# Edge tiles on GpSimd: relu(a + b) written directly, in place of max(a, -b) with bias rows on TensorE

## The diff under test

GpSimd's tile becomes an add of the pointer b_j and a maximum with zero, so it is relu(a + b_j) like ScalarE's. b is kept with its own sign. The bias that TensorE puts into PSUM is now the same for all neighbours (the centred b2, `bias16`, already there for the first layers). The rows of b_j times W2 go, with their copy by ScalarE, their split by GpSimd, their stores and their loads, and the semaphores around them.

```diff
 # GpSimd
-    last = nc.gpsimd.tensor_scalar(hid[:, h % HR, m, :], ab[:, buf, 0, :], BIG, ab[:, buf, 1, j:j + 1],
-                                   ALU.min, ALU.max)
+    last = nc.gpsimd.tensor_scalar(hid[:, h % HR, m, :], ab[:, buf, 0, :], ab[:, buf, 1, j:j + 1], 0.0,
+                                   ALU.add, ALU.max)
...
-    nc.gpsimd.memset(cb[:, :, :], 0.0).then_inc(s_clear, 1)
-    def bias_high(q): ...   # cast to bf16, subtract
-    def bias_rest(q): ...   # cast to bf16, subtract
...
     for h in range(PER):
         hidden(0, 0, h, True)
     rsqrt(2, LAST)
-    bias_high(LAST - 1)
-    bias_rest(LAST - 1)
-    for h in range(PER, HR):
-        hidden(0, 0, h, True)
-    bias_high(LAST)
-    bias_rest(LAST)
-    for h in range(HR, PIECES):
+    for h in range(PER, PIECES):
         hidden(0, 0, h, True)
 # TensorE
-    def l3_bias(q):         # bias row and nbs times w2n into bank 7
...
-    pe.wait_ge(s_cb[c % CR], (b * (CHUNKS // CR) + c // CR + 1) * 16)
...
-    nc.tensor.matmul(z_of(c, k * BANK, BANK), ones16[:, :],
-                     cb[:, c % CR, k * BANK * P:(k + 1) * BANK * P],
+    nc.tensor.matmul(z_of(c, k * BANK, BANK), ones16[:, :], bias16[:, 1, :, :],
                      start=True, stop=False, skip_group_check=True)
 # ScalarE
-    nc.scalar.activation(by_maker(nbs)[:, :, 0:PJ], of_bank[:, :, 0:PJ], ACT.Copy, scale=-1.0)
-    nc.scalar.activation(by_maker(nbs)[:, :, PJ:J], of_bank[:, :, PJ:J], ACT.Copy).then_inc(s_abe, 1)
-    def l3_bias(q):         # copy of bank 7 to crest
+    copy_bank(bs[:, :, :], 7).then_inc(s_abe, 1)
 # SyncE
-    keep_c(q)               # three stores of split rows per group
-    load_c(b, c, first)     # one load of bias rows per chunk
```

More of the change, by code:

```diff
@@ L49, in graph_layers_kernel @@
     HR = 4
-    CR = 4
-    SPLITS = 3
     AJ = 2
@@ L55, in graph_layers_kernel @@
     HALF = 4
-    BIG = 3.0e38
     with ExitStack() as ctx:
@@ L69, in graph_layers_kernel @@
         a_kept = nc.dram_tensor("a_kept", [GRAPHS, P, P], F32, kind="Internal").ap()
-        nb_kept = nc.dram_tensor("nb_kept", [GRAPHS, P, P], F32, kind="Internal").ap()
-        c_kept = nc.dram_tensor("c_kept", [SPLITS, GRAPHS, P, P], BF16, kind="Internal").ap()
+        b_kept = nc.dram_tensor("b_kept", [GRAPHS, P, P], F32, kind="Internal").ap()
         ident = sb("ident", [P, P])
@@ L86, in graph_layers_kernel @@
         w2c = sb("w2c", [P, P])
-        w2n = sb("w2n", [P, P])
         rowB = sb("rowB", [P, 2, P])
@@ L127, in graph_layers_kernel @@
         ats = sb("ats", [P, G, P])
[L128 to L131, removed]
+        bs = sb("bs", [P, G, P])
         ab = sb("ab", [P, 2, 2, P])
@@ L217, in graph_layers_kernel @@
         s_x3b = sem("residual_ready")
[L219 to L223, removed]
         s_abk = sem("a_and_b_kept")
@@ L226, in graph_layers_kernel @@
         s_sturn = sem("sync_turn")
-        s_clear = sem("edge_bias_cleared")
         s_ab2 = [sem(f"a_and_b_of_graph_loaded{k}") for k in range(2)]
-        s_cb = [sem(f"edge_bias_of_chunk_loaded{k}") for k in range(CR)]
         s_hid = sem("hidden_ready")
@@ L311, in keep_ab @@
                     .then_inc(s_abk, 16)
-                sp.dma_start(nb_kept[bass.ds(q * G, G), :, :].rearrange("g k n -> k g n"), nbs[:, :, :])\
+                sp.dma_start(b_kept[bass.ds(q * G, G), :, :].rearrange("g k n -> k g n"), bs[:, :, :])\
                     .then_inc(s_abk, 16)
[L315 to L319, removed]
             def step(t, on):
                 if on[1]: kept(t + 1)
-                if on[7]: keep_c(t - 7)
                 if on[3]: for_l2(t - 3)
@@ L329, in within @@
             def within(t):
-                return {1: t + 1 < GROUPS, 3: 0 <= t - 3 < GROUPS, 5: t >= 5, 7: t >= 7}
+                return {1: t + 1 < GROUPS, 3: 0 <= t - 3 < GROUPS, 5: t >= 5}
             for_xq(0)
@@ L334, in _ @@
             kept(0)
-            for t in range(8):
+            for t in range(LAGS + 1):
                 step(t, within(t))
-            with sp.Fori(8, GROUPS - 1) as t:
-                step(t, within(8))
+            with sp.Fori(LAGS + 1, GROUPS - 1) as t:
+                step(t, within(LAGS + 1))
             for t in range(GROUPS - 1, GROUPS + 3):
@@ L344, in load_ab @@
                     .then_inc(s_ab2[buf], 16)
-                sp.dma_start(ab[:, buf, 1:2, :], nb_kept[bass.ds(b, 1), :, :].rearrange("g k n -> k g n"))\
+                sp.dma_start(ab[:, buf, 1:2, :], b_kept[bass.ds(b, 1), :, :].rearrange("g k n -> k g n"))\
                     .then_inc(s_ab2[buf], 16)
[L348 to L354, removed]
             def store(b):
@@ L359, in store @@
                              x_all[:, bass.ds(b, 1), :]).then_inc(s_out, 16)
-            sp.wait_ge(s_clear, 1)
             sp.wait_ge(s_abk, 32 * (GROUPS - 2))
@@ L364, in _ @@
                 load_ab(b, b)
-            sp.wait_ge(s_cst, 16 * SPLITS * (GROUPS - 4))
-            for c in range(CR):
-                load_c(0, c, True)
             keep_ab(GROUPS - 2)
-            keep_c(GROUPS - 4)
-            keep_c(GROUPS - 3)
-            keep_c(GROUPS - 2)
             keep_ab(GROUPS - 1)
-            keep_c(GROUPS - 1)
-            for c in range(CR, CHUNKS):
-                load_c(0, c, True)
             sp.wait_ge(s_abk, 32 * GROUPS)
-            sp.wait_ge(s_cst, 16 * SPLITS * GROUPS)
-            for c in range(CHUNKS):
-                load_c(1, c, False)
             with sp.Fori(1, GRAPHS // 2) as h:
@@ L387, in _ @@
                     load_ab(b, k)
-                    for c in range(CHUNKS):
-                        load_c(b, c, False)
                     store(b - 2)
@@ L484, in l2_support @@
                 pe.wait_ge(s_x2e, q + 1)
-                free(pe, s_ce, q - 1)
+                free(pe, s_abe, q - 1)
                 for g in range(G):
@@ L513, in l3_inputs @@
                     .then_inc(s_ab, 1)
-            def l3_bias(q):
[L516 to L522, removed]
             def layers(t, on):
@@ L537, in layers @@
                 if on[3]: l1_x2T(t - 3)
-                if on[5]: l3_bias(t - 5)
                 if on[1]: l0_x1T(t - 1)
@@ L568, in _ @@
             l3_inputs(LAST)
-            l3_bias(LAST)
-            pe.wait_ge(s_ce, GROUPS)
+            pe.wait_ge(s_abe, GROUPS)
             edge_chunks(0, range(1, CHUNKS), True)
@@ L662, in l2_x3T @@
                 copy_bank(x3T[:, :, :], 6).then_inc(s_x3e, 1)
-            def by_maker(t):
-                return t[:, :, :].rearrange("p g (c j) -> p (g c) j", j=J)
             def l3_inputs(q):
-                of_bank = bank[7][:, :].rearrange("p (c j) -> p c j", j=J)
                 act.wait_ge(s_ab, q + 1)
@@ L671, in l3_inputs @@
                 nc.scalar.activation(ats[:, :, :], graphs_of(6), ACT.Identity, bias=e_b1_sb[:, 0:1])
-                nc.scalar.activation(by_maker(nbs)[:, :, 0:PJ], of_bank[:, :, 0:PJ], ACT.Copy, scale=-1.0)
-                nc.scalar.activation(by_maker(nbs)[:, :, PJ:J], of_bank[:, :, PJ:J], ACT.Copy).then_inc(s_abe, 1)
-            def l3_bias(q):
-                act.wait_ge(s_c, q + 1)
-                act.wait_ge(s_c16, q)
-                copy_bank(crest[:, 0, :, :], 7).then_inc(s_ce, 1)
+                copy_bank(bs[:, :, :], 7).then_inc(s_abe, 1)
             def layers(t, on):
@@ L830, in layers @@
                 if on[5]: rsqrt(2, t - 5)
-                if not isinstance(t, int) or t > LAGS: bias_high(t - LAGS - 1)
                 if on[3]: l1_residual(t - 3)
@@ L836, in layers @@
                 if on[0]: degree(t)
-                if not isinstance(t, int) or t > LAGS: bias_rest(t - LAGS - 1)
             run_layers(pool, layers)
@@ L910, in _ @@
             step(nc.vector.tensor_scalar(w2c[:, :], e_w2_sb[:, :], mean_c[:, 0:1], None, ALU.subtract))
-            step(nc.vector.tensor_scalar(w2n[:, :], w2c[:, :], -1.0, None, ALU.mult))
             step(nc.vector.tensor_scalar(rowB[:, 1, :], rowB[:, 1, :], mean_c[:, 1:2], None, ALU.subtract))
@@ L921, in _ @@
                                                rowH[row, k, t, :].unsqueeze(1).to_broadcast([1, BANK, P])))
[L922 to L927, removed]
             dve.wait_ge(s_set, 6)
```

## The program it belongs to

```python
hi = jnp.einsum('bsh,hk->bsk', x, W1[:H])
hj = jnp.einsum('bsh,hk->bsk', x, W1[H:])
h = jax.nn.relu(hi[:, :, None, :] + hj[:, None, :, :] + b1)
y = jnp.einsum('bijk,kl->bijl', h, W2) + b2
y = _layernorm(y, gamma, beta)
out = jnp.einsum('bij,bijh->bih', adj, y)
```

## Where the time went without the edit

| | before |
|---|---|
| median of 3 runs | 2935.89 us (2927.4 to 2939.18) |
| profiled execution, own time | 2926.47 us |
| span in its profile | 2924.6 us |
| busy: TensorE matmul / weight load | 2636.2 / 2403.7 us |
| busy: VectorE | 2644.2 us |
| busy: ScalarE | 2790.5 us |
| busy: GpSimd | 2716.0 us |
| chain that ended last | GpSimd 74% (line 847: 73%), "issue" 12%, ScalarE 7%, TensorE 4% |
| HBM traffic | 35.78 MB read, 18.87 MB written |

### One profiled run, no edit

The page is one execution under the profiler, slowest core; times in us unless marked ns, Lnnn a source line. Parts: engine busy times, 40 slices in busy tenths (PEclk is TensorE's granted clock), DMA queues, the critical chain, the costliest instruction groups (busy, mean ns, idle before and its releaser), DMA issues.

```text
span 2924.6 us, 101287 instructions
## 1 busy us (share of the span) xinstructions
PE 2636.2 (90%) x20130; PEld 2403.7 (82%) x20130; DVE 2644.2 (90%) x10517; ACT 2790.5 (95%) x18627; POOL 2716.0 (93%) x7515
## 2 busy tenths in 40 slices
PE   5888699999999999999999999999999999999997
PEld 4776488888888888888888888888888888888887
DVE  4878389999999999999999999999999999999998
ACT  3888599999999999999999999999999999999998
POOL 2556599999999999999999999999999999999998
PEclk9999899999999999999999999999999999999999
DMA  3343200000000000000000000000000000000000
GB/s 95 111 123 104 61 18 8 5 8 8 8 8 8 5 8 8 8 8 8 6 7 8 8 8 8 7 6 8 8 8 8 8 6 8 8 8 8 8 5 7
DMA packets 117243, 56.31 MB, mean 19 GB/s; under 512 B 32064, under 2 KB 115520, under 8 KB 117056
## 3 DMA queue, kind: packets, MB, share of 16 engines
q1 hardware_dynamic: 117056, 54.69, 6.9%
HBM read 35.78 MB, written 18.87 MB: 19 GB/s over the span
## 4 chain that ended last, share of the span: by engine, by line
POOL 74%; issue 12%; ACT 7%; PE 4%; DVE 1%; POOLq 1%; DMA 0%; SPq 0%; ACTq 0%; DVEq 0%
POOL hid L847 73%; ACT y L588 2%; ACT junk L722 1%; PE psum L400 1%; POOL fin L853 1%; ACT att L625 1%; PE psum L487 1%; DVE acc L1102 1%; POOLq L844 0%; PE psum L520 0%; PE psum L446 0%; ACT supp L655 0%; DMA rowB<-in_L_gnn_b_dram 0%; ACT crest L579 0%; ACT adjT L579 0%
## 5 line engine op out<-in xcount | busy, mean ns | idle before, releaser
L847 POOL TENSOR_SCALAR hid<-ab 128x128 f32<-128x128 f32 x7168 | 2481.5, 366 | 0.0
L1102 DVE SCALAR_TENSOR_TENSOR acc<-psum,wt,acc 128x128 f32<-128x128 f32 x8064 | 2154.3, 337 | 53.9
L722 ACT ACTIVATE junk<-psum 128x128 f32<-128x128 f32 x8192 | 2161.2, 384 | 7.9 <-PE psum L559 1.5
L722 ACT ACTIVATION_READ_ACCUMULATOR junk<-psum 128x1 f32 x8192 | 2042.5, 317 | 0.0
L559 PEld LDWEIGHTS psum<-w2c,hid 128*128 128x128 f32 x14336 | 1930.2, 192 | 70.6
L559 PE MATMUL psum<-w2c,hid 128*128 128x128 f32 x14336 | 1933.1, 275 | 0.0
L552 PE MATMUL psum<-cb,ones 128*128 128x512 bf16 x2048 | 782.1, 382 | 191.0 <-POOL hid L847 125.1
L712 ACT ACTIVATE hida<-ab 128x128 f32 (+1 forms) x1024 | 513.2, 514 | 0.0
L552 PEld LDWEIGHTS psum<-cb,ones 128*128 128x128 bf16 x2048 | 202.7, 99 | 297.6 <-DVE acc L1102 285.3
L559 PE MATMUL psum<-w2c,hida 128*128 128x128 f32 x2048 | 312.4, 275 | 0.0
L559 PEld LDWEIGHTS psum<-w2c,hida 128*128 128x128 f32 x2048 | 269.8, 192 | 0.1
(11 more groups left out here) (124 smaller groups left out, 1203.9 us busy)
## 6 DMA issues: line engine op xcount, KB each, us to landing
cb<-c_kept SPq DMA_DIRECT2D x512, 10.5 KB
c_kept<-c SPq DMA_DIRECT2D x48, 128.0 KB, 3.0
xq<-in_x_dram SPq DMA_DIRECT2D x16, 256.0 KB, 2.8
adjq<-in_adj_dram SPq DMA_DIRECT2D x16, 256.0 KB, 2.9
x_all<-in_x_dram SPq DMA_DIRECT2D x16, 256.0 KB, 3.4
adj_all<-in_adj_dram SPq DMA_DIRECT2D x16, 256.0 KB, 3.8
adjr<-in_adj_dram SPq DMA_DIRECT2D x16, 256.0 KB, 2.8
a_kept<-ats SPq DMA_DIRECT2D x16, 256.0 KB, 2.4
```

The source lines that it names most:

```text
L722: last = nc.scalar.activation(junk[:, slot * J + m, :], z_of(c, m), ACT.Square, accum_out=ss[:, slot, m:m + 1])
L847: last = nc.gpsimd.tensor_scalar(hid[:, h % HR, m, :], ab[:, buf, 0, :], BIG, ab[:, buf, 1, j:j + 1], ALU.min, ALU.max)
L1102: nc.vector.scalar_tensor_tensor(out=a, in0=z_of(c, m), scalar=wt[:, slot, m:m + 1], in1=before, op0=ALU.mult, op1=ALU.add).then_inc(s_acc, 1)
```

## On the chip

The edit cost 82.6% of the run time.

The kernel after takes 5358.61 us (median of 4 runs, 5357.12 to 5360.26), the kernel before 2937.21 us (median of 4, 2927.4 to 2939.18). The ratio of the means is 1.8256, with a 95% interval of 1.8214 to 1.8298: 83% slower. The medians differ by 2421 us.

The account below looks back on a forecast made before the run. GpSimd's edge-tile instruction, run 7168 times with no idle time before it, was taken to bound the kernel. 2936 us less 25 for the dropped bias work plus 287 for a dearer tile gave 3198 us, range 2895 to 3560.

Parts of the forecast that it names:

- GpSimd bounds the edge stage and 1 ns per tile is worth 7.2 us: Edge stage: the rewritten GpSimd instruction runs 7168 times with no idle time before it, so 1 ns is 7.2 us.
- dropping the bias rows saves 25 us: Before the edge stage: 7.6 us hand-over, 3.6 us earlier split, 14 us for sixteen groups' copy, products and splits.
- the add costs at most 91 ns more: GpSimd's edge tile: from 366 ns to at most 457, up to 652 us; 40 ns was taken, 287 us.
- the tile stays at 366 ns as its price depends on the number of operands: GpSimd's edge tile: operation does not set the price, kernel ends at 2911 us; faster by over 0.5% had 0.27.

## Review

### Why the prediction was wrong

The prediction was 3198 us, with a range of 2895 to 3560, and slower at 67%; the kernel took 5358.61 us. The direction was right, the size was off by a factor of nine (262 us forecast, 2421 us measured), and the range did not hold it.

**The main cause of the measured outcome** is the price of one GpSimd instruction: the 128x128 tile by minimum and then maximum took 366 ns, a tile of the same shape by add and then maximum takes 718 ns. It runs 7168 times on an engine that had no slack. From the first to the last of these tiles the kernel took 2559.5 us before and 5035.8 us after, 2476 us more, which less the 45 us of an earlier start is the difference of the two spans. With the quick instruction put back into the changed kernel, and all else of the change kept, the kernel took 2900.78 us, so this one instruction makes 2458 us of its 5358.61; the kernel before took 2926.02 us beside it.

**That GpSimd bounds the edge stage and 1 ns per tile is worth 7.2 us: right.** 352 ns more per instruction, or 345 ns from tile to tile, gave 2476 us. The two differ as neighbours overlap a little: 7168 times 366 ns is 2623 us, and from the first tile to the last it was 2559.5 us.

**That dropping the bias rows saves 25 us: right in size, in part by luck.** With the quick instruction kept and only the bias rows dropped, the kernel was 25 us faster by the medians and 30 us by the means (21 to 39 by the interval). Of the 25 us forecast, 11 had been read from the trace, for the wait and the splits just before the edge stage, and 14 had been guessed. GpSimd's first tile started 40 to 45 us earlier, which is more than the sum had. The sum had no term of its own for a gap of 15.19 us in which GpSimd of the kernel before did nothing, ahead of the split before those two:

```profile
345.85 0.61 POOL L814 CAST c<-crest 128x512 bf16<-128x512 f32 x1 [15.19 <-issue]
```

How the gain divides among these parts was not measured.

**That the add costs at most 91 ns more: the step that failed.** The prediction took the add of two whole tiles, 457 ns, as an upper bound for an add of a tile and a pointer, as if one streamed operand less could not cost more. It then took 40 ns for the term, 287 us; it measured 352 ns, 2476 us. With the maximum left out, the add of a pointer alone took 600 ns, 143 ns more than the add with a second streamed tile. Here the instruction of one kind (tensor with tensor) gave no bound for the price of the other kind (tensor with scalars).

**The rival, that the tile stays at 366 ns as its price depends on the number of operands: wrong too**, by the same runs. It came from multiply and add costing 453 and 457 ns in the tensor-tensor kind. In the kind with scalars the operations matter, and their order does: with maximum and minimum exchanged and the immediate still first, the tile went from 364 to 702 ns.

**That a slow tile takes the addition, or takes the pointer in the first place**, as first thought after the result, fell as well. Two comparisons with the pointer first and maximum before minimum took 715 ns without any addition; an addition of an immediate, with the pointer second, 712 ns; minimum with the pointer and then maximum with zero, just the operand places of the change, 361 ns. Three pairs of operations were measured, each with the pointer first and with the pointer second. Minimum followed by maximum is quick in both places; maximum followed by minimum, and add followed by maximum, are slow in both. Why that is so stays open: no run looks inside the engine, and neither other pairs nor a minimum or a maximum alone were measured. The section on performance versus the Vector engine in the Trainium skill's page "GPSIMD Engine Reference" says that a loop body of up to two operations per element is bound by the port, at 1.03 cycles an element. The runs do not bear that out as a rule for this instruction: two instructions of two operations each on a tile of the same shape differ by 352 ns over 128 elements, 2.75 ns each. By that sentence alone the change would have cost nothing.

### What to carry to other kernels

On GpSimd, an instruction with scalar operands had a price of its own for the operations and their order, from 361 to 717 ns on a tile of the same shape: take it from a row of the same kind and the same operations, or measure that one form, before rebuilding anything around it. Where such an instruction fills an engine, algebra that keeps it in the quick form pays well: writing relu(a + b) - b as minimum and maximum and adding b times W2 elsewhere costs this kernel 25 to 30 us and saves 2458. A bound taken from a neighbouring kind of instruction is a guess, and the range has to be as wide as one.

### What the runs showed of the hardware that was not expected

- A pair of comparisons on a 128x128 f32 tile on GpSimd costs 361 to 364 ns as minimum, maximum and 702 to 715 ns as maximum, minimum. From tile to tile the kernels with the quick pair need 356 to 357 ns and those with a slow pair 699 to 704.
- An add of a pointer alone (600 ns) costs more than an add of two whole tiles (456 ns).
- A second operation isn't free behind an add: the maximum there costs 117 ns. The quick pair of two operations (364 ns) costs less than the add alone (600 ns).
- In the stretch from 1000 to 2000 us the granted TensorE clock was 1.00 of full speed before and is 0.85 in the kernel after, as a mean between the two levels of 1.2 and 2.4 GHz. TensorE's busy time there fell from 929 to 607 us; for 297 us of this stretch it waited for GpSimd's tiles before a bias matmul. Its mean matmul on GpSimd's tiles went from 275 to 323 ns. This costs the kernel little, as GpSimd is 99.7% busy in the same stretch and TensorE has time to spare.
- For tensor with tensor, the two shapes in the kernel after give (1275 - 456) / 384 = 2.13 ns an element. The page "GPSIMD Engine Reference" of the Trainium skill has about 2.6 cycles an element for it, in its section on performance versus the Vector engine, and a clock of 1.2 GHz, in its section on specifications: an estimate of 2.17 ns from its figures, with which the trace agrees. What the slow pairs cost per element and what they cost per instruction was not taken apart, as all tiles have 128 columns.
